# A transformer block: reciprocal norms as a power of -1/2 on GpSimd, and the score mask written into PSUM by ScalarE

## The chip, the cores and the metric

The kernel runs on one core of one Trainium2 chip. The metric is device time in microseconds of one execution: the median over the runs shown is 5096.99 us (3 runs, 5094.6 to 5105.19).

## What is computed

The input x has 2 sequences of 1024 tokens of width 128. Four blocks add to it in turn: a causal attention in three passes (a), a stack of six layers, a causal attention with a positional bias (b), and the same stack of six layers again. So twelve layers run in all, and most of the time is theirs. One layer, cut to what the change touches:

```python
q = l2norm(q) * qs;  k = l2norm(k) * ksc          # t / max(norm(t), 1e-12), 16 heads of 64
q = q*cos*scale + rotate_half(q)*sin*scale         # k alike, with 1/scale
sim = einsum(q, k) * 8                             # windows of 32 queries by 64 keys
sim = where(mask, -max, sim); attn = softmax(sim)
x = attn @ v @ Wo + x
xn = (x - mu) / sqrt(var + 1e-5) * g + bln         # layer norm over 128
x = (a * gelu(gate)) @ W2 + b2 + x                 # a, gate = split(xn @ W1 + b1)
```

## The kernel before, in words

Every engine has its own program, written out by hand; semaphores order them. Each engine works strictly in the order of its program, so what stands behind a wait waits too.

The layers run as a software pipeline over **turns**. A layer has 16 turns, one per tile of 128 tokens (`TILES`), and the loop `Fori(0, DEPTH - 1)` goes over layers without draining. In turn i an engine does pieces of several tiles: the projection of tile i+3 or i+4, the transposes of tile i+2, the scores of tile i+1, the mixing of tile i. Four tiles make a **chunk** of 512 tokens for the layer norm and the feed-forward part. In this text, the turn in which a chunk's statistics are made (`chunk_at(i, 6, ...)`, lines 1191 to 1210, 1366 to 1385, 1560 to 1575) is the **norm turn**; the three turns after it hold the three GELU parts; in the next norm turn the chunk's output is added to the stream. Four turns make a **cycle**; there are 4 cycles in a layer and 48 in the program.

What the steps of one turn do, engine by engine, as far as the change touches them:

- TensorE (lines 1259 to 1278): `mix(i-1, 1)`, `project_qk(i+3, 1)`, in a norm turn `ln_mean(i)`, in the turn after it `ln_spread(i)`, then `transpose_q(i+2)`, `score(i+1)`, `transpose_k(i+2)`, `gate`, `project_qk(i+4, 0)`, `transpose_p`, `project`, `mix(i, 0)`, `value_rows`, `other`, `output`. `score` first multiplies the identity with the mask (line 1112, two products of 512 columns, which start the accumulation in banks 4 and 5) and then adds 64 small products to it (line 1118). `other` (line 1222) waits for ScalarE's GELU. `ln_spread` (line 1218) waits for VectorE's diagonal matrix and for `out_done`, the addition of the last chunk's output to the stream.
- ScalarE (lines 1398 to 1416): `take_mixed(i-1, 1)` (line 1354), `square_qk(i+3, 1)` (line 1296), `place_q`, `place_k`, `exponentials(i+1)` (Exp, line 1344), `square_qk(i+4, 0)`, `place_p`, `deviations(i+3)` (Sqrt over 128x32 sums of squares, line 1378), `ln_deviation(i)` (Sqrt, line 1385), `gelu(i)` (line 1396), and copies. Exp, Sqrt and Gelu each need another function table, and the compiler puts a table load before each change.
- VectorE (lines 1610 to 1625): `take_mixed(i-1, 1)` (line 1543), `ln_centre`, `ln_scale`, `rotate_qk(i+3, 1)`, `subtract_maxima`, `sum_qk(i+3, 1)` (line 1503), `sums`, `rotate_qk(i+4, 0)`, `reciprocal_norms(i+3)` (a maximum with 1e-12, line 1511, and a reciprocal, line 1513), `ln_factors(i)` (a reciprocal, line 1571, and the diagonal matrix, line 1573), `take_projected`, `take_mixed(i, 0)`, `sum_qk(i+4, 0)`, `product`, `stream(i)` (lines 1606 and 1607; it counts `out_done`).
- GpSimd (lines 1461 to 1468): `add_rotated(i+3, 1)` (line 1435), `normalise(i+1)` (line 1452), `scale_to_unit(i+3, 0)` and `(i+3, 1)` (line 1443; each waits for the reciprocal norms), `add_rotated(i+4, 0)`.

`causal` (lines 266 to 854) runs the two attention blocks; eight times in the program it makes a layer norm with a Sqrt on ScalarE (line 793) and a reciprocal on VectorE (line 674) in the middle of a stream of exponentials.

Of the kernel before, what the change touches and what calls it, by code (L numbers as in the profile page):

```python
# [24 lines left out]
ALU = mybir.AluOpType  # L25
# [3 lines left out]
P = 128  # L29
# [3 lines left out]
QT = SEQ // P  # L33
# [60 lines left out]
def build(nc, t, out, scratch):  # L94
    with ExitStack() as ctx:
# [18 lines left out]
        eps_col = sb("eps_col", [P, 1])  # L114
        lnc = sb("lnc", [P, SEQ])
# [133 lines left out]
        with nc.Block() as block:  # L249
# [7 lines left out]
            @block.gpsimd  # L257
            def _(pool):
                nc.gpsimd.memset(mean_w[:], 1.0 / P)
                nc.gpsimd.memset(ones_w[:], 1.0)  # L260
                nc.gpsimd.memset(eps_col[:], LN_EPS)

# [3 lines left out]
        def causal(kind):  # L266
# [62 lines left out]
            with ExitStack() as local:  # L329
# [127 lines left out]
                with nc.Block() as block:  # L457
# [191 lines left out]
                    def _(dve):  # L649
# [97 lines left out]
                    def _(act):  # L747
# [33 lines left out]
                        def beside(what, u, x):  # L781
# [29 lines left out]
                    def _(pool):  # L811
# [36 lines left out]
                        for g in STEPS:  # L848
                            for s in range(12):
# [3 lines left out]
                                elif one and one[0] == "project":  # L853
                                    split_projected(one[1], one[2])
                            quad_values(g - 1)

        def layers(call):
            with ExitStack() as local:
                def lb(name, shape, dt=F32):
# [23 lines left out]
                rn = lb("rn", [P, 2, LH])  # L883
                qt_ = lb("qt", [P, 2, LH // 2, P])
# [17 lines left out]
                lin = sem("l_in")  # L902
                IN = {n: sem("l_" + n) for n in ("wq_in", "wk_in", "sc_in", "wv_in", "w1_in", "w2_in")}
                N = {n: sem("l_" + n) for n in (
                    *(what + of for what in "qk" for of in ("_ready", "_squared", "_summed", "_read", "_rotated", "_unit", "_turned", "_placed")),
                    "sd_done", "rmax_done", "rn_done", "s_ready", "mx_done", "s_read", "exp_done", "sum_done", "rl_done", "p_done", "p_turned", "p_placed",
# [105 lines left out]
                with nc.Block() as block:  # L1012
# [21 lines left out]
                    def _(pe):  # L1034
                        def program(L, turns, final):
# [22 lines left out]

                            def transpose_q(t):
# [9 lines left out]
                                turn_over("q", qkn[:, 0, :])  # L1069
# [30 lines left out]
                            def score(t):  # L1100
# [3 lines left out]
                                if t >= 2:  # L1104
                                    pe.wait_ge(*done("y_read_a", 2 * t - 2))
                                    pe.wait_ge(*done("y_read_v", 2 * t - 2))
                                elif t:
                                    pe.wait_ge(*done("s_read", t))
                                pe.wait_ge(*done("q_placed", t + 1))
                                pe.wait_ge(*done("k_placed", t + 1))  # L1110
                                for x in range(2):
                                    nc.tensor.matmul(ps[:, 4 + x, :], identb[:],
# [632 lines left out]
```

## Time and profile before

| | |
|---|---|
| median of the runs | 5096.99 us |
| the profiled execution: its time, its span | 5103.52 us, 5101.7 us |
| TensorE busy | 4634.5 us (91%) |
| VectorE busy | 3759.8 us (74%) |
| ScalarE busy | 3283.4 us (64%) |
| GpSimd busy | 2202.9 us (43%) |
| ScalarE's table loads in the layers | 520, 1283 ns each |

Busy shares are means over the whole span. The layers hold the stretches from about 1060 to 2780 us and from about 3230 to 5090 us; the rest is the causal attention and the changeovers. A row of the timeline gives the start, the time from there to the end of the last of the merged instructions, the engine, the line, the operation with what it writes and reads, and, in brackets, how long the engine sat idle before it and what ended that. Matmul ends are modelled, so the distance from one start to the next is the better measure of what a TensorE piece takes.

### The profile page before, as it was taken

To read this page: it belongs to the slowest core of one execution; us is meant where nothing else is said; L and a number is where in the kernel's file an instruction comes from. 1 tells how busy PE (TensorE), PEld (TensorE's weight loads), DVE (VectorE), ACT (ScalarE), POOL (GpSimd) and SP (SyncE) were. 2 spreads that over 40 slices of the span, in tenths; PEclk is the share of its full clock that TensorE was granted. 3 is DMA by queue.
4 is the path that set the end of the run, shared out by engine and by line. 5 is a ranking of instruction groups with operands and counts; after the bars stand their busy time and mean duration, and the time that the engine had idled before them with its cause. 6 is when DMAs were issued, how large, how long until landed. Compare 5 with 4: busy or idle time off the path is not lost. (4 is left out here: it accounts for less than half of the span.)

```text
span 5101.7 us, 123489 instructions
## 1 busy us (share of the span) xinstructions
PE 4634.5 (91%) x50168; PEld 2740.3 (54%) x50168; DVE 3759.8 (74%) x5802; ACT 3283.4 (64%) x5283; POOL 2202.9 (43%) x1271
## 2 busy tenths in 40 slices
PE   6999988869999999999999599789999999999997
PEld 2333333336666666666666233256666666666664
DVE  4777777157888888888887287268888887888884
ACT  1666666337777777777777146257777777777774
POOL 1111100036656565665654010066566565656551
PEclk6999999679999999999999679689999999999998
DMA  3221120000000000000000120000000000000000
GB/s 78 41 42 37 28 34 3 2 32 10 10 7 19 2 23 2 15 10 15 10 6 2 41 47 2 31 10 10 2 15 10 15 10 14 11 2 23 2 6 9
DMA packets 70037, 87.82 MB, mean 17 GB/s; under 512 B 22533, under 2 KB 44289, under 8 KB 68865
## 3 DMA queue, kind: packets, MB, share of 16 engines
q1 hardware_dynamic: 69448, 79.56, 6.8%
q8 instruction: 421, 6.90, 0.6%
q14 instruction: 168, 1.37, 0.1%
HBM read 65.11 MB, written 13.63 MB: 15 GB/s over the span
## 5 line engine op out<-in xcount | busy, mean ns | idle before, releaser
L1049 PE MATMUL ps<-l_wqk,l_xa 128*128 128x512 f32 x1536 | 768.8, 624 | 51.5 <-DVE l_rs L1495 40.2
L660 DVE TENSOR_REDUCE a_pm<-ps 128x1 f32<-128x512 f32 (+3 forms) x912 | 561.6, 657 | 203.3 <-PE ps L560 198.3
L1156 PE MATMUL ps<-l_yb,l_mh 128*128 128x256 f32 x3072 | 710.0, 381 | 0.0
L757 ACT ACTIVATE a_pt<-ps 128x512 f32<-128x512 f32 x864 | 475.0, 600 | 327.1 <-PE ps L566 324.7
L1452 POOL TENSOR_TENSOR l_pn<-l_pe,l_rl 128x1024 f32<-128x1024 f32 x192 | 365.6, 1904 | 616.5 <-DVE l_rl L1533 613.6
L1156 PEld LDWEIGHTS ps<-l_yb,l_mh 128*128 128x128 f32 x3072 | 564.6, 190 | 71.5 <-issue 2.4
L1296 ACT ACTIVATE l_sq<-ps 128x1024 f32<-128x1024 f32 x384 | 390.2, 1016 | 317.2 <-PE ps L1049 317.2
L1495 DVE TENSOR_TENSOR l_rs<-ps,l_tab 128x512 f32<-128x512 f32 x768 | 491.1, 681 | 0.0
L1049 PEld LDWEIGHTS ps<-l_wqk,l_xa 128*128 128x128 f32 x1536 | 277.6, 194 | 383.7 <-issue 337.0
L1443 POOL TENSOR_TENSOR l_qkn<-l_rc,l_rn 128x1024 f32<-128x1024 f32 x192 | 386.7, 2014 | 203.0 <-DVE l_rn L1513 203.0
L1435 POOL TENSOR_TENSOR l_rc<-l_rc,l_rs 128x1024 f32<-128x1024 f32 x192 | 451.7, 2353 | 44.1 <-DVE l_rs L1495 44.1
L1503 DVE TENSOR_REDUCE l_ss<-l_sq 128x16 f32<-128x1024 f32 x384 | 464.9, 1211 | 2.8
L1140 PE MATMUL ps<-l_ptl,l_xw 64*128 64x256 f32 x3072 | 442.9, 406 | 22.4 <-DVE l_yb L1543 14.9
L1055 PE MATMUL ps<-ident,l_qkn 128*128 128x128 f32 x3072 | 412.4, 278 | 2.2 <-ACT l_qt L1303 2.2
L1055 PEld LDWEIGHTS ps<-ident,l_qkn 128*128 128x128 f32 x3072 | 346.3, 142 | 120.7 <-issue 97.2
L1222 PE MATMUL ps<-l_lnx,l_w 128*128 128x512 f32 (+1 forms) x576 | 319.3, 637 | 94.2 <-ACT l_gl L1396 83.3
L1140 PEld LDWEIGHTS ps<-l_ptl,l_xw 64*128 64x128 f32 x3072 | 269.4, 188 | 243.3 <-issue 137.2
L1354 ACT ACTIVATE l_yb<-ps 128x256 f32<-128x256 f32 x768 | 251.6, 381 | 215.9 <-PE ps L1140 215.6
L1435 POOL TENSOR_TENSOR lnc<-lnc,l_rs 128x1024 f32<-128x1024 f32 x96 | 226.4, 2358 | 326.8 <-DVE l_rs L1495 326.8
L560 PE MATMUL ps<-a_ks,a_qs 48*128 48x128 bf16 (+3 forms) x1728 | 316.7, 288 | 54.7 <-DMA a_ks<-scratch 33.8
L1318 ACT ACTIVATE l_kt<-ps 128x512 f32<-128x512 f32 x384 | 207.9, 594 | 243.3 <-PE ps L1055 243.3
L1543 DVE COPY l_yb<-ps 128x256 f32<-128x256 f32 x768 | 288.7, 418 | 65.7 <-PE ps L1140 40.0
(222 smaller groups left out, 8806.7 us busy)
## 6 DMA issues: line engine op xcount, KB each, us to landing
l_wqk<-in_lWqkv SPq DMA_DIRECT2D x24, 512.0 KB, 3.6
scratch<-a_parts SPq DMA_DIRECT2D x12, 768.0 KB, 4.2
a_qs<-scratch SPq DMA_DIRECT2D x72, 128.0 KB
a_ks<-scratch SPq DMA_DIRECT2D x72, 128.0 KB
l_wvt<-in_lWvT SPq DMA_DIRECT2D x12, 512.0 KB, 5.1
l_wo<-in_lWo SPq DMA_DIRECT2D x12, 512.0 KB, 6.3
l_w<-in_lW SPq DMA_DIRECT2D x12, 341.0 KB, 2.8
scratch<-b_parts SPq DMA_DIRECT2D x4, 768.0 KB, 4.8
```

Of the source, the lines that this page charges most:

```text
L660: nc.vector.tensor_reduce(to, src, AX.X, ALU.max).then_inc(s1_free, 1)
L757: nc.scalar.activation(pt[:, K % 3, n - GROUPS[k][0], :], ps[:, 3 + N2 % 3, :], ACT.Exp).then_inc(s2_free, 1)
L1049: last = nc.tensor.matmul(ps[:, x, :], xa[:, u, o:o + P], wqk[:, a * INNER + x * CH:a * INNER + (x + 1) * CH], start=True, stop=True)
L1055: last = nc.tensor.transpose(ps[:, 2 + x // 4, (x % 4) * P:(x % 4 + 1) * P], src[:, x * P:(x + 1) * P], ident[:])
L1140: last = nc.tensor.matmul(ps[:, 4 + e, w * 256:(w + 1) * 256], xw[rows, t % 2, ww, :], ptl[rows, :, 32 * ww:32 * ww + 32], start=True, sto ...
L1156: last = nc.tensor.matmul(ps[:, 6, 0:2 * P], mh[:, h, :], yb[:, n % 2, h, :], start=h == 0, stop=h == LH - 1, skip_group_check=True)
L1296: nc.scalar.activation(sq[:, a, :].rearrange("p (x n) -> p x n", x=2), ps[:, 0:2, :], ACT.Square).then_inc(N["qk"[a] + "_squared"], 1)
L1435: nc.gpsimd.tensor_tensor(turned(t, a), turned(t, a), rs[:, a, :], ALU.add).then_inc(N["qk"[a] + "_rotated"], 1)
L1443: nc.gpsimd.tensor_tensor(qkn[:, a, :].rearrange("p (h d) -> p h d", d=LD), turned(t, a).rearrange("p (h d) -> p h d", d=LD), rn[:, a, :]. ...
L1452: nc.gpsimd.tensor_tensor(pn[:, :, :], pe_[:, :, :], rl[:].unsqueeze(2).to_broadcast([P, LH, 2 * WIN]), ALU.mult).then_inc(N["p_done"], 1)
L1495: ins = nc.vector.tensor_tensor(dsin[:, :, lo:lo + 32], src[:, :, hi:hi + 32], tab[:, 2 * a + 1, t % QT, lo:lo + 32].unsqueeze(1).to_broad ...
L1503: nc.vector.tensor_reduce(ss[:, a, :], sq[:, a, :].rearrange("p (h d) -> p h d", d=LD), AX.X, ALU.add).then_inc(N["qk"[a] + "_summed"], 1)
```

## The change

It has two parts.

**Power on GpSimd.** ScalarE no longer takes square roots in the layers and in `causal` (it adds eps with Identity). VectorE bounds the sums of squares into a new tile `rmax` and no longer takes the reciprocals. GpSimd raises `rmax` (128x32, once a turn) and the layer norm's variances (128x4, once a cycle; 128x8 in `causal`) to the power -1/2, with a tile of constants as the exponent. The first layer norms of each block (`stream_norm`) keep Sqrt and reciprocal.

**The mask.** ScalarE copies the mask into PSUM banks 4 and 5 before the scores of a tile; TensorE only adds to it. TensorE waits for the mask ahead of the last of its eight transposes of q. `mix` opens its accumulation once per bank, so that the bits that say "add here" are left set, and two products per call set them at first.

```diff
 # causal, VectorE and ScalarE and GpSimd
-                                dve.wait_ge(side_free, number + 1)
-                                nc.vector.reciprocal(rdev, dev).then_inc(rstd_done, 1)
                                 dve.wait_ge(rstd_done, norms(what, u) + 1)
...
-                                nc.scalar.activation(dev, side[:, 0:QT], ACT.Sqrt, bias=eps_col[:, 0:1]).then_inc(side_free, 1)
+                                nc.scalar.activation(dev, side[:, 0:QT], ACT.Identity, bias=eps_col[:, 0:1]).then_inc(side_free, 1)
...
+                                elif one and one[0] in ("var", "var2"):
+                                    pool.wait_ge(side_free, order[one] + 1)
+                                    nc.gpsimd.tensor_tensor(rdev, dev, minus_half[:, 0:QT], ALU.pow).then_inc(rstd_done, 1)
 # layers, TensorE
+                            def scores_may_start(t):
...
+                                pe.wait_ge(*done("mask_placed", t + 1))
+                                pe.wait_ge(*done("q_placed", t + 1))
+                                pe.wait_ge(*done("k_placed", t + 1))
...
-                                turn_over("q", qkn[:, 0, :])
+                                for x in range(8):
+                                    if x == 7:
+                                        scores_may_start(t - 1)
+                                    last = nc.tensor.transpose(ps[:, 2 + x // 4, (x % 4) * P:(x % 4 + 1) * P],
+                                                               qkn[:, 0, x * P:(x + 1) * P], ident[:])
+                                last.then_inc(N["q_turned"], 1)
...
-                                for x in range(2):
-                                    nc.tensor.matmul(ps[:, 4 + x, :], identb[:],
-                                                     lmask[:, t % QT, :].unsqueeze(1).to_broadcast([P, 8, 2 * WIN]),
-                                                     start=True, stop=False, skip_group_check=True)
...
-                                                                ptl[rows, :, 32 * ww:32 * ww + 32], start=True, stop=True)
+                                                                ptl[rows, :, 32 * ww:32 * ww + 32], start=w == 0, stop=True, skip_group_check=True)
 # layers, ScalarE
+                            def place_mask(t):
...
+                                if t >= 2:
+                                    act.wait_ge(*done("y_read_a", 2 * t - 2))
+                                    act.wait_ge(*done("y_read_v", 2 * t - 2))
...
+                                nc.scalar.activation(ps[:, 4:6, :].rearrange("p e (g j) -> p (e g) j", j=2 * WIN),
+                                                     lmask[:, t % QT, :].unsqueeze(1).to_broadcast([P, LH, 2 * WIN]), ACT.Copy).then_inc(N["mask_placed"], 1)
...
                                 take_mixed(i - 1, 1)
+                                place_mask(i + 1)
                                 square_qk(i + 3, 1)
...
-                                deviations(i + 3)
 # layers, GpSimd
+                            def reciprocal_norms(t):
...
+                                pool.wait_ge(*done("rmax_done", t + 1))
+                                pool.wait_ge(*done("q_unit", t))
+                                pool.wait_ge(*done("k_unit", t))
+                                nc.gpsimd.tensor_tensor(rn[:, :, :].rearrange("p a h -> p (a h)"), rmax[:, :, :].rearrange("p a h -> p (a h)"),
+                                                        minus_half[:], ALU.pow).then_inc(N["rn_done"], 1)
+
+                            def ln_factors(i):
...
+                                pool.wait_ge(*done("dev_done", c + 1))
+                                nc.gpsimd.tensor_tensor(rdev[:], dev[:], minus_half[:, 0:4], ALU.pow).then_inc(N["rstd_done"], 1)
...
                                 normalise(i + 1)
+                                reciprocal_norms(i + 3)
                                 scale_to_unit(i + 3, 0)
                                 scale_to_unit(i + 3, 1)
                                 add_rotated(i + 4, 0)
                                 next_table(i + 4, 0)
+                                ln_factors(i)
 # layers, VectorE
-                                nc.vector.reciprocal(rn[:, :, :], rn[:, :, :]).then_inc(N["rn_done"], 1)
+                            def bound_squares(t):
...
+                                nc.vector.tensor_scalar(rmax[:, :, :], ss[:, :, :], 1e-24, None, ALU.max).then_inc(N["rmax_done"], 1)
...
-                                nc.vector.reciprocal(rdev[:], dev[:]).then_inc(N["rstd_done"], 1)
                                 dve.wait_ge(*done("rstd_done", c + 1))
...
-                                reciprocal_norms(i + 3)
-                                ln_factors(i)
+                                bound_squares(i + 3)
                                 take_projected(i)
                                 take_mixed(i, 0)
                                 sum_qk(i + 4, 0)
+                                ln_factors(i)
                                 product(i)
                                 stream(i)
```

How the instructions stand now, at the three places on which the prediction rests. First ScalarE in a turn with a GELU, in a layer after the first (`l_yb` are mixed values, `l_sq` squares, `l_qt` and `l_kt` the transposed q and k, `l_pe` the exponentials, `l_ptl` the transposed probabilities, `l_ss` the sums of squares, `l_gl` the GELU), before:

```order
L1354 ACTIVATE l_yb<-ps 128x8x32 x2
L1296 ACTIVATE l_sq<-ps 128x1024
L1303 ACTIVATE l_qt<-ps 128x1024
L1318 ACTIVATE l_kt<-ps 128x4x128 x2
L1344 ACT_TABLE_LOAD
L1344 ACTIVATE l_pe<-l_pe 128x1024
L1296 ACTIVATE l_sq<-ps 128x1024
L1327 ACTIVATE l_ptl<-ps 128x1024
L1378 ACT_TABLE_LOAD
L1378 ACTIVATE l_ss<-l_ss 128x32
L1396 ACT_TABLE_LOAD
L1396 ACTIVATE l_gl<-ps,l_b 128x512
```

and in the changed kernel:

```order
L1378 ACTIVATE l_yb<-ps 128x8x32 x2
L1319 ACTIVATE ps<-l_lmask 128x1024
L1307 ACTIVATE l_sq<-ps 128x1024
L1327 ACTIVATE l_qt<-ps 128x1024
L1342 ACTIVATE l_kt<-ps 128x4x128 x2
L1368 ACT_TABLE_LOAD
L1368 ACTIVATE l_pe<-l_pe 128x1024
L1307 ACTIVATE l_sq<-ps 128x1024
L1351 ACTIVATE l_ptl<-ps 128x1024
L1413 ACT_TABLE_LOAD
L1413 ACTIVATE l_gl<-ps,l_b 128x512
```

The mask (L1319) stands between the mixed values and the squares; the square root and its table load are gone from between the probabilities and the GELU. In the turn after a norm turn the load before the exponentials goes too, since no other table came between.

Second, GpSimd in a norm turn (`l_pn` are normalised probabilities, `l_qkn` q and k of unit length, `l_rc` and `lnq` rotated q and k, `l_rdev` the layer norm's factors), before:

```order
L1435 TENSOR_TENSOR lnq<-lnq,l_rs 128x1024
L1452 TENSOR_TENSOR l_pn<-l_pe,l_rl 128x1024
L1443 TENSOR_TENSOR l_qkn<-l_rc,l_rn 128x1024
L1443 TENSOR_TENSOR l_qkn<-lnq,l_rn 128x1024
L1435 TENSOR_TENSOR l_rc<-l_rc,l_rs 128x1024
```

and in the changed kernel:

```order
L1452 TENSOR_TENSOR lnq<-lnq,l_rs 128x1024
L1485 TENSOR_TENSOR l_pn<-l_pe,l_rl 128x1024
L1470 TENSOR_TENSOR l_rn<-l_rmax,minus_half 128x32
L1460 TENSOR_TENSOR l_qkn<-l_rc,l_rn 128x1024
L1460 TENSOR_TENSOR l_qkn<-lnq,l_rn 128x1024
L1452 TENSOR_TENSOR l_rc<-l_rc,l_rs 128x1024
L1478 TENSOR_TENSOR l_rdev<-l_dev,minus_half 128x4
```

The norms' power (L1470) stands ahead of the two products with them in every turn; the layer norm's power (L1478) stands last in the norm turn, behind both products and the sum.

Third, VectorE at the end of a norm turn (`l_lns` is the diagonal matrix, `l_xa` the stream, `l_lnx` the chunk that is normalised), before:

```order
L1511 TENSOR_SCALAR l_rn<-l_ss 128x32
L1513 RECIPROCAL l_rn<-l_rn 128x32
L1571 RECIPROCAL l_rdev<-l_dev 128x4
L1573 TENSOR_TENSOR l_lns<-ident,l_rdev 128x512
L1538 REGISTER_ALU
L1543 COPY l_yb<-ps 128x8x32 x2
L1503 TENSOR_REDUCE l_ss<-l_sq 128x16
L1606 SCALAR_TENSOR_TENSOR l_xa<-ps,l_gcols,l_xb 64x512
L1607 SCALAR_TENSOR_TENSOR l_xa<-ps,l_gcols,l_xb 64x512
```

and in the changed kernel:

```order
L1547 TENSOR_SCALAR l_rmax<-l_ss 128x32
L1572 REGISTER_ALU
L1577 COPY l_yb<-ps 128x8x32 x2
L1539 TENSOR_REDUCE l_ss<-l_sq 128x16
L1605 TENSOR_TENSOR l_lns<-ident,l_rdev 128x512
L1638 SCALAR_TENSOR_TENSOR l_xa<-ps,l_gcols,l_xb 64x512
L1639 SCALAR_TENSOR_TENSOR l_xa<-ps,l_gcols,l_xb 64x512
L1572 REGISTER_ALU
L1577 COPY l_yb<-ps 128x8x32 x2
```

The diagonal matrix has moved behind the copy and the sum, and directly ahead of the two additions to the stream and of the next turn's first copy.

## Rows read from the trace of the kernel before

**Rows 1.** Busy time by stretch: the turn after a norm turn, and a cycle's sum.
```profile
core 0: us, PE busy (x) PEld busy (x) DVE busy (x) ACT busy (x) POOL busy (x), PEclk, DMA share, GB/s
3541.92:3559.54 17.62, 17.05 (x205) 11.11 (x203) 15.79 (x24) 13.39 (x20) 9.92 (x6) 1.00 0.10 31
...
sum 69.93, PE 67.90 PEld 44.81 DVE 58.67 ACT 52.44 POOL 47.05; mean PE 16.98 PEld 11.20 DVE 14.67 ACT 13.11 POOL 11.76
```
**Rows 2.** Timeline, TensorE, the turn after a norm turn.
```profile
3543.74 1.02 PE L1218 MATMUL ps<-l_lns,ones_w 128*128 128x512 f32 x2
3544.60 1.04 PE L1055 MATMUL ps<-ident,l_qkn 128*128 128x128 f32 x8
3545.47 0.59 PE L1112 MATMUL ps<-l_lmask,identb 128*128 128x512 bf16 x2
3546.00 1.48 PE L1118 MATMUL ps<-l_kt,l_qt 64*32 64x64 f32 x128
3547.41 1.09 PE L1055 MATMUL ps<-ident,l_qkn 128*128 128x128 f32 x8
...
3556.41 0.44 PE L1097 MATMUL ps<-ident,l_xa 128*128 128x128 f32 x2
3557.42 1.12 PE L1222 MATMUL ps<-l_lnx,l_w 128*128 128x512 f32 x2 [0.57 <-ACT l_gl L1396]
...
3561.36 1.04 PE L1055 MATMUL ps<-ident,l_qkn 128*128 128x128 f32 x8
```
**Rows 3.** Timeline, ScalarE, the second turn after a norm turn.
```profile
3559.66 0.66 ACT L1354 ACTIVATE l_yb<-ps 128x256 f32<-128x256 f32 x2 [0.32 <-PE ps L1140]
3561.56 1.03 ACT L1296 ACTIVATE l_sq<-ps 128x1024 f32<-128x1024 f32 x1 [1.25 <-PE ps L1049]
...
3570.60 1.28 ACT L1378 ACT_TABLE_LOAD   x1
3571.90 0.23 ACT L1378 ACTIVATE l_ss<-l_ss 128x32 f32<-128x32 f32 x1
3572.14 1.28 ACT L1396 ACT_TABLE_LOAD   x1
```
**Rows 4.** Timeline, VectorE, a norm turn and the first copy after it.
```profile
3537.29 0.17 DVE L1511 TENSOR_SCALAR l_rn<-l_ss 128x32 f32<-128x32 f32 x1
...
3537.92 0.69 DVE L1573 TENSOR_TENSOR l_lns<-ident,l_rdev 128x512 f32<-128x512 f32 x1
...
3541.04 0.74 DVE L1606 SCALAR_TENSOR_TENSOR l_xa<-ps,l_gcols,l_xb 64x512 f32<-64x512 f32 x1 [0.63 <-PE ps L1254]
3541.79 0.76 DVE L1607 SCALAR_TENSOR_TENSOR l_xa<-ps,l_gcols,l_xb 64x512 f32<-64x512 f32 x1
3542.58 0.76 DVE L1543 COPY l_yb<-ps 128x256 f32<-128x256 f32 x2
```
**Rows 5.** Timeline, GpSimd, the same norm turn; last row: the turn after it.
```profile
3537.98 2.39 POOL L1443 TENSOR_TENSOR l_qkn<-l_rc,l_rn 128x1024 f32<-128x1024 f32 x1 [0.99 <-DVE l_rn L1513]
3540.34 1.90 POOL L1443 TENSOR_TENSOR l_qkn<-lnq,l_rn 128x1024 f32<-128x1024 f32 x1
3542.20 2.35 POOL L1435 TENSOR_TENSOR l_rc<-l_rc,l_rs 128x1024 f32<-128x1024 f32 x1
...
3556.51 1.90 POOL L1443 TENSOR_TENSOR l_qkn<-l_rc,l_rn 128x1024 f32<-128x1024 f32 x1 [0.99 <-DVE l_rn L1513]
```
**Rows 6.** Groups by line and shape, GpSimd: small products (busy us, mean ns | idle before).
```profile
L954 POOL TENSOR_TENSOR l_tab<-l_base,l_sc 128x256 f32<-128x256 f32 x48 | 34.1, 733 | 0.0
L951 POOL TENSOR_TENSOR l_tab<-l_base,l_sc 128x512 f32<-128x512 f32 x24 | 30.8, 1282 | 241.2 <-SPq L981 241.2
```
**Rows 7.** Groups by line and shape, VectorE: the bound, its reciprocal, causal's reciprocal.
```profile
L1513 DVE RECIPROCAL l_rn<-l_rn 128x32 f32<-128x32 f32 x192 | 67.8, 353 | 6.6
L1511 DVE TENSOR_SCALAR l_rn<-l_ss 128x32 f32<-128x32 f32 x192 | 34.8, 181 | 1.9 <-ACT l_ss L1378 1.9
...
L674 DVE RECIPROCAL rdev<-dev 128x8 f32<-128x8 f32 x8 | 1.6, 203 | 18.4 <-ACT dev L793 18.4
```
**Rows 8.** Groups by line and shape, ScalarE: copies of q and p, causal's exponentials' loads.
```profile
L1303 ACT ACTIVATE l_qt<-ps 128x1024 f32<-128x1024 f32 x192 | 196.3, 1023 | 78.1 <-PE ps L1055 78.1
...
L757 ACT ACT_TABLE_LOAD x8 | 10.3, 1283 | 36.4 <-PE ps L566 36.3
```

More of the change, by code:

```diff
@@ L114, in build @@
         eps_col = sb("eps_col", [P, 1])
+        minus_half = sb("minus_half", [P, 2 * LH])
         lnc = sb("lnc", [P, SEQ])
@@ L1103, in score @@
                                     return
[L1104 to L1110, printed above, removed]
[L1111 to L1114 removed]
+                                if t + 1 >= tiles:
+                                    scores_may_start(t)
                                 for h in range(LH):
@@ L1278, in program @@
                                 output(i)
+                        for x in range(2):
+                            last = nc.tensor.matmul(ps[:, 4 + x, :], identb[:], lmask[:, 0, :].unsqueeze(1).to_broadcast([P, 8, 2 * WIN]), start=True, stop=True)
+                        last.then_inc(written, 1)
                         program(0, BEFORE, False)
@@ L1296, in square_qk @@
                                 nc.scalar.activation(sq[:, a, :].rearrange("p (x n) -> p x n", x=2), ps[:, 0:2, :], ACT.Square).then_inc(N["qk"[a] + "_squared"], 1)
+                            def place_mask(t):
+                                if not 0 <= t < tiles:
+                                    return
+                                if t >= 2:
+                                    act.wait_ge(*done("y_read_a", 2 * t - 2))
+                                    act.wait_ge(*done("y_read_v", 2 * t - 2))
+                                elif t:
+                                    act.wait_ge(*done("s_read", t))
+                                else:
+                                    act.wait_ge(written, call + 1)
+                                nc.scalar.activation(ps[:, 4:6, :].rearrange("p e (g j) -> p (e g) j", j=2 * WIN),
+                                                     lmask[:, t % QT, :].unsqueeze(1).to_broadcast([P, LH, 2 * WIN]), ACT.Copy).then_inc(N["mask_placed"], 1)
                             def place_q(t):
@@ L1371, in ln_square @@
                                 nc.scalar.activation(lns[:], lnx[:], ACT.Square).then_inc(N["squared"], 1)
-                            def deviations(t):
-                                if not 0 <= t < tiles:
-                                    return
-                                act.wait_ge(*done("q_summed", t + 1))
-                                act.wait_ge(*done("k_summed", t + 1))
-                                nc.scalar.activation(ss[:, :, :], ss[:, :, :], ACT.Sqrt).then_inc(N["sd_done"], 1)
                             def ln_deviation(i):
@@ L1384, in ln_deviation @@
                                 act.wait_ge(*done("var_ready", c + 1))
-                                nc.scalar.activation(dev[:], ps[:, 7, 0:4], ACT.Sqrt, bias=eps_col[:, 0:1]).then_inc(N["dev_done"], 1)
+                                nc.scalar.activation(dev[:], ps[:, 7, 0:4], ACT.Identity, bias=eps_col[:, 0:1]).then_inc(N["dev_done"], 1)
                             def gelu(i):
@@ L1569, in ln_factors @@
                                     return
-                                dve.wait_ge(*done("dev_done", c + 1))
-                                nc.vector.reciprocal(rdev[:], dev[:]).then_inc(N["rstd_done"], 1)
                                 dve.wait_ge(*done("rstd_done", c + 1))
```

22 lines of the change are left out of this document (15 added, 7 removed).

## The prediction

> **What bounds the kernel now.** The program is twelve layers of four cycles, so I read one cycle and multiply by 48. The chain that ended last shows only the closing additions, so it says nothing here. The first view is busy time by stretch [rows 1]: a plain cycle of the layers takes 69.93 us, TensorE is busy for 67.90 of it at a granted clock of 1.00, VectorE for 58.67, ScalarE for 52.44, GpSimd for 47.05. So TensorE bounds the layers, and only two things shorten a cycle: work taken from TensorE, and its idle 69.93 - 67.90 = 2.03 us. The second view, TensorE's timeline [rows 2], shows both. The mask's products start at 3545.47 and the scores at 3546.00, so the mask costs 0.53 us a turn. The idle time lies ahead of the feed-forward product that waits for the GELU (0.57 us in this turn). ScalarE's timeline says why the GELU is late [rows 3]: ahead of its own load stand the Sqrt's load and the Sqrt, 3570.60 to 3572.14, 1.54 us.
>
> **What goes.** (a) The mask's products: 4 x 0.53 = 2.1 us a cycle. (b) The wait for the GELU: 1.54 us less ahead of it covers waits of 0.57 to 0.9 us, so all 2.0 us a cycle go. Together 4.1 us a cycle, 48 x 4.1 = 197 us.
>
> **What comes without a cost.** ScalarE's mask copy: the shape of the copy of q, 1.02 us [rows 8]; writing PSUM from a broadcast tile has no row, and I bound it by the mixed values' pair, 0.66 us, and the squares, 1.03 us [rows 3]. It stands where ScalarE waits 1.25 us for TensorE [rows 3], between 3560.3 and 3561.56, so it is hidden; that cover is thin, and gone wherever VectorE's copy of the mixed values, which the mask waits for, is late. VectorE loses the reciprocal (0.35 us a turn [rows 7]), which hid behind TensorE anyway. The two products per call that set the bits are nothing.
>
> **GpSimd's power** has no row, and all hangs on it. From below: a plain product takes 733 ns for 256 columns and 1282 for 512 [rows 6], so 2.14 ns a column and 184 ns fixed, 0.25 us for 32 columns. From above: as long as the longest GpSimd row, 2.35 us [rows 5]; no row excludes more. The nearest row is VectorE's reciprocal of the same 32 columns: 353 ns against 181 for a plain pass [rows 7], 5.4 ns a column more. A power is a logarithm, a product and an exponential; I count three such steps, 16 ns a column: 0.25 + 0.52 = **0.8 us** for 128x32, and 0.26 us for 128x4. By the Trainium skill (GPSIMD Engine Reference, "Performance versus the Vector engine") GpSimd takes about twice VectorE's time on elementwise work, which speaks against the move; an estimate by that page, twice the reciprocal's 353 ns, is 0.7 us, and the sum would then be some 5 us lower.
>
> In an ordinary turn 0.8 us is hidden. Before, the norms were ready for GpSimd 0.5 us after the bound (3537.29 + 0.17 against 3537.98 [rows 4, 5]), and the product that follows ends at 3558.41, 2.95 us ahead of the transposes that read it, 3561.36 [rows 5, 2]. So 3.45 us less the 1.1 us that the turn gets shorter: up to about 2.3 us cost an ordinary turn nothing.
>
> **What the norm turn pays.** The layer norm's power is last in GpSimd's program, and VectorE waits for it with the stream's additions and the next copy queued behind. On the clock of before: bound done 3537.46 [rows 4]; norms' power to 3538.3; two products, 1.86 from start to start [rows 5], to 3542.0; the sum, 2.35, to 3544.4; the layer norm's power to 3544.65; the diagonal matrix 0.69 to 3545.3; two additions, 1.5, to 3546.8 [rows 4]. TensorE stood at `ln_spread`, which needs both, at 3543.74 [rows 2]. (The norm turn's own mask moves both alike.) So TensorE newly waits **3.1 us** in the turn after a norm turn. Then the copy ends 0.75 later at 3547.55, and the mask behind it at 3548.6; TensorE has done `ln_spread` (0.86) and seven transposes (0.76) at 3548.5 and waits 0.1; ScalarE squares and places q until 3550.5, while the scores end at 3548.7 + 1.4 = 3550.1, so the transposes of k wait 0.4; VectorE, nearly 4 us late in its busiest turn (15.79 of 17.62 us [rows 1]), passes on some 0.2 in the next. That is 0.7 more, 3.8 us a cycle, 182 us.
>
> One row of that chain changes. The product at 3537.98 took 2.39 us and its twin at once after it 1.90; the slow one ran beside VectorE's diagonal matrix, 3537.92 to 3538.61 [rows 5, 4]. In the new order nothing of that kind runs there, so I used 1.9; with 2.39 kept, the sum is 48 x 0.49 = 24 us higher. The Trainium skill (SBUF — State Buffer, "Who interferes with whom") says that a VectorE instruction with two SBUF inputs blocks GpSimd's reads, and the diagonal matrix is one; by that rule 1.9 is right, and the trace agrees with it (0.49 us lost to a 0.69 us instruction).
>
> **Causal.** The loads of 1.28 us before and after the deviations go (eight ahead of exponentials [rows 8]), and VectorE's waits for the deviation, 18.4 us in eight [rows 7], shorten by one load each, less a power of about 0.3 us. VectorE and ScalarE do not bound there; I take 4 us off, between 0 and 10.
>
> **The sum.** 48 x (3.8 - 4.1) - 4 = -18 us. The profiled execution took 5103.5 us, so 5085 by it; it stands 6.5 us above the median of the runs, and by the median it is 5097 - 18 = **5079 us**. Nearly all that the change wins it gives back in one turn of four.
>
> How it hangs on the power: 0.1 us more puts 0.1 + 0.0125 us into the norm turn's chain, 48 x 0.11 = 5.4 us. At 0.25 us the result is 5049; at 0.95 it leaves what a measurement of this kernel can tell from no change (0.2%, 10 us); at 1.13 it is 5097; from 1.3 on it is slower.
>
> **Rivals.**
> 1. *The power is slow enough to lose* (1.3 to 2.3 us): the same chain on GpSimd, longer. For it: the upper bound lies there, and no row shows what a power costs. Against: the reciprocal is cheap on VectorE. At 1.8 us: 5079 + 54 = 5133.
> 2. *GpSimd becomes the bound* (over 2.3 us): then each turn's transposes wait for the unit vectors too. At 3.0 us: 5079 + 22 x 5.4 = 5198, and 0.7 in each of 144 other turns, 101: 5300; each further 0.1 about 20 us.
> 3. *The mask is not hidden*: if it takes 1.5 us or starts 0.5 late, ScalarE's squares follow it and 144 turns get up to 0.5 us longer, 72 us: 5150. Against: the gap of 1.25 in every turn.
> 4. *The norm turn's chain is hidden*: VectorE had 11 us idle a cycle; if all the delay went into it, 197 us stay won and the time is 4896. Against: TensorE itself waits for the additions, with nothing behind it to do.
> 5. *The time goes nowhere*: the GELU is held by something else and the mask's time reappears as waits for placed q. 5097.
>
> **Chances.** Forecast with the power from 0.25 to 1.3 us: 0.50 (0.40 of it faster, 0.10 within 0.2%), its own range 5049 to 5110. Rival 1: 0.18; rival 2: 0.15; rival 3: 0.08; rival 4: 0.06; rival 5: 0.03. So faster 0.40 + 0.06 = 0.46, the same 0.10 + 0.03 with rounding 0.14, slower 0.18 + 0.15 + 0.08 = 0.41, less rounding 0.40. The range leaves out rival 4 and the upper part of rival 2 (0.11): 5040 to 5300.
>
> **What would show it.** Right: GpSimd's power near 0.8 us; no mask products on TensorE; no idle time ahead of `other`; 268 table loads in the layers in place of 520 (24 in place of 44 a layer in the loop); VectorE idle some 4 us ahead of the diagonal matrix, released by GpSimd, 48 times; TensorE idle some 3 us ahead of `ln_spread`, released by the additions. Wrong: a power far from 0.8 us; transposes of q that wait for GpSimd in ordinary turns; squares on ScalarE that start later after the mask; a cycle that is short in the turn after the norm turn.

## The result and the profile after

The changed kernel takes **5932.17 us** (median of 4 runs, 5928.39 to 5937.56) against 5096.25 us (4 runs of the kernel before): a ratio of 1.163, 95% interval 1.1618 to 1.1646. It is 836 us slower. The forecast of 5079 us fell, and with it the range of 5040 to 5300. The profiled execution has a span of 5926.4 us, against 5101.7 before.

The page's first part for the kernel after (busy time of each engine); the mean granted clock of TensorE over the span is 0.877, before 0.937:

```profile
PE 4804.5 (81%) x49788; PEld 2868.1 (48%) x49788; DVE 3708.3 (63%) x5554; ACT 3107.5 (52%) x5019; POOL 3279.9 (55%) x1520
```

TensorE is busy 170 us *longer* than before (4634.5), though it has 380 instructions fewer, and idle 1121.9 us in place of 467.2. The groups by line and shape show what GpSimd's power costs (busy us, mean ns | idle before):

```profile
L1470 POOL TENSOR_TENSOR l_rn<-l_rmax,minus_half 128x32 f32<-128x32 f32 x192 | 1044.2, 5438 | 115.2 <-DVE l_rmax L1547 114.1
...
L1460 POOL TENSOR_TENSOR l_qkn<-l_rc,l_rn 128x1024 f32<-128x1024 f32 x192 | 365.2, 1902 | 25.5
...
L1478 POOL TENSOR_TENSOR l_rdev<-l_dev,minus_half 128x4 f32<-128x4 f32 x48 | 48.8, 1017 | 62.5 <-ACT l_dev L1402 62.5
L857 POOL TENSOR_TENSOR rdev<-dev,minus_half 128x8 f32<-128x8 f32 x8 | 13.1, 1640 | 223.0 <-ACT dev L793 223.0
```

5.44 us for 32 columns, 1.64 for 8, 1.02 for 4: (5438 - 1017) / 28 = 158 ns a column and 0.39 us fixed. The forecast had 0.8 and 0.26 us. The stretches of one cycle answer to [rows 1], beginning with a norm turn:

```profile
3974.21:3995.90 21.69, 19.50 (x213) 13.09 (x211) 13.91 (x20) 11.63 (x19) 17.53 (x7) 0.92 0.01 2
3995.90:4023.00 27.10, 18.57 (x202) 12.04 (x201) 16.82 (x25) 11.64 (x18) 15.70 (x8) 0.81 0.06 20
4023.00:4042.50 19.50, 16.97 (x200) 11.43 (x198) 14.06 (x19) 12.93 (x19) 19.25 (x13) 0.91 0.09 29
4042.50:4063.64 21.14, 17.00 (x200) 11.48 (x198) 13.84 (x21) 13.23 (x20) 16.64 (x7) 0.92 0.01 2
sum 89.43, PE 72.04 PEld 48.04 DVE 58.63 ACT 49.42 POOL 69.12; mean PE 18.01 PEld 12.01 DVE 14.66 ACT 12.36 POOL 17.28
```

The cycle takes 89.43 us in place of 69.93, and no engine fills it: GpSimd has 69.12 us of work. What fills it are waits. TensorE's timeline, where [rows 2] stood before:

```profile
4006.41 2.05 PE L1226 MATMUL ps<-l_lns,ones_w 128*128 128x512 f32 x2 [8.53 <-DVE l_xa L1639]
4008.26 1.91 PE L1084 MATMUL ps<-ident,l_qkn 128*128 128x128 f32 x8
...
4027.27 1.58 PE L1084 MATMUL ps<-ident,l_qkn 128*128 128x128 f32 x8 [2.29 <-POOL l_qkn L1460]
4028.78 2.06 PE L1126 MATMUL ps<-l_kt,l_qt 64*32 64x64 f32 x128
...
4048.42 1.94 PE L1084 MATMUL ps<-ident,l_qkn 128*128 128x128 f32 x8 [3.94 <-POOL l_qkn L1460]
```

In the turn after a norm turn it waits 8.53 us for the stream's additions, and in the ordinary turns shown 2.29 and 3.94 us for the scaled queries. Summed over the span, in the view of waits (us, times, longest):

```profile
DVE l_lns L1605 <- POOL l_rdev L1478: 434.6, 48, 10.3
...
PE ps L1084 <- POOL l_qkn L1460: 362.1, 145, 5.5
...
PE ps L1226 <- DVE l_xa L1639: 338.9, 46, 8.5
```

Behind each long wait TensorE is slow as well: eight transposes take 1.91 us that took 1.04 [rows 2]. The stretches around the first of these waits, with the granted clock in the column behind POOL's count:

```profile
4000.00:4006.41 6.41, 0.00 (x0) 0.03 (x1) 2.21 (x4) 0.00 (x0) 4.12 (x3) 0.53 0.00 0
4006.41:4010.10 3.69, 3.69 (x11) 2.22 (x11) 2.21 (x5) 1.97 (x2) 0.00 (x0) 0.50 0.01 2
4010.10:4011.71 1.61, 1.61 (x129) 1.52 (x129) 1.61 (x3) 1.02 (x1) 0.00 (x0) 0.84 0.00 0
4012.00:4020.00 8.00, 8.00 (x42) 5.80 (x42) 7.76 (x11) 5.94 (x7) 4.62 (x3) 1.00 0.22 68
```

TensorE did nothing in the first of these stretches. In the next one it works at 0.50, the lower of its two levels (1.2 GHz of 2.4), then at 0.84 in the mean, and from 4012 on at 1.00.

Why 5.44 us cannot hide, although GpSimd is idle 20 us a cycle, is read from GpSimd's and VectorE's timelines of an ordinary turn. GpSimd:

```profile
4058.60 1.90 POOL L1485 TENSOR_TENSOR l_pn<-l_pe,l_rl 128x1024 f32<-128x1024 f32 x1 [3.82 <-DVE l_rl L1567]
4061.05 5.44 POOL L1470 TENSOR_TENSOR l_rn<-l_rmax,minus_half 128x32 f32<-128x32 f32 x1 [0.55 <-DVE l_rmax L1547]
```

VectorE:

```profile
4052.20 1.22 DVE L1555 TENSOR_REDUCE l_mx<-ps 128x16 f32<-128x1024 f32 x1 [3.80 <-PE ps L1126]
...
4057.01 1.22 DVE L1565 TENSOR_REDUCE l_lsum<-l_pe 128x16 f32<-128x1024 f32 x1 [1.21 <-ACT l_pe L1368]
4058.27 0.25 DVE L1567 RECIPROCAL l_rl<-l_lsum 128x16 f32<-128x16 f32 x1
...
4060.80 0.17 DVE L1547 TENSOR_SCALAR l_rmax<-l_ss 128x32 f32<-128x32 f32 x1
```

It is a **ring**: the transposes of q, the scores, their maxima, the exponentials and their sums, the normalising, the power, the scaled queries, and the transposes of the next turn. Each waits for the one before, since on GpSimd the power stands behind the normalising and on VectorE the bound stands behind the sums and a rotation. What is added to a link above the ring's slack is added to the turn.

### The profile page after: what moved, and what is told of

The parts are those of the page before. It is cut to its first block and busy times, and to the rows that moved or that the text cites. A ratio compares the mean times of both kernels' runs of the same rounds, so it can differ in the third digit from the quotient of the medians.

```text
span 5926.4 us, 122851 instructions
## 1 busy us (share of the span) xinstructions
PE 4804.5 (81%) x49788; PEld 2868.1 (48%) x49788; DVE 3708.3 (63%) x5554; ACT 3107.5 (52%) x5019; POOL 3279.9 (55%) x1520
## 5 line engine op out<-in xcount | busy, mean ns | idle before, releaser
L1470 POOL TENSOR_TENSOR l_rn<-l_rmax,minus_half 128x32 f32<-128x32 f32 x192 | 1044.2, 5438 | 115.2 <-DVE l_rmax L1547 114.1
L1084 PE MATMUL ps<-ident,l_qkn 128*128 128x128 f32 x1536 | 296.4, 357 | 368.6 <-POOL l_qkn L1460 362.1
L1084 PEld LDWEIGHTS ps<-ident,l_qkn 128*128 128x128 f32 x1536 | 245.6, 186 | 535.0 <-issue 515.5
L1452 POOL TENSOR_TENSOR l_rc<-l_rc,l_rs 128x1024 f32<-128x1024 f32 x192 | 452.2, 2355 | 44.8 <-DVE l_rs L1530 44.8
L1555 DVE TENSOR_REDUCE l_mx<-ps 128x16 f32<-128x1024 f32 x192 | 234.8, 1223 | 376.6 <-PE ps L1126 375.9
L1319 ACT ACTIVATE ps<-l_lmask 128x1024 f32<-128x1024 bf16 x192 | 197.2, 1027 | 516.8 <-DVE l_yb L1577 516.5
L1327 ACT ACTIVATE l_qt<-ps 128x1024 f32<-128x1024 f32 x192 | 196.7, 1025 | 482.0 <-PE ps L1084 482.0
L1226 PE MATMUL ps<-l_lns,ones_w 128*128 128x512 f32 x96 | 95.6, 1098 | 353.5 <-DVE l_xa L1639 338.9
## 6 DMA issues: line engine op xcount, KB each, us to landing
l_wqk<-in_lWqkv SPq DMA_DIRECT2D x24, 512.0 KB, 3.6
l_wvt<-in_lWvT SPq DMA_DIRECT2D x12, 512.0 KB, 5.0
l_wo<-in_lWo SPq DMA_DIRECT2D x12, 512.0 KB, 6.8
```

The lines of the kernel that those rows point to most:

```text
L1084: last = nc.tensor.transpose(ps[:, 2 + x // 4, (x % 4) * P:(x % 4 + 1) * P], qkn[:, 0, x * P:(x + 1) * P], ident[:])
L1452: nc.gpsimd.tensor_tensor(turned(t, a), turned(t, a), rs[:, a, :], ALU.add).then_inc(N["qk"[a] + "_rotated"], 1)
L1470: nc.gpsimd.tensor_tensor(rn[:, :, :].rearrange("p a h -> p (a h)"), rmax[:, :, :].rearrange("p a h -> p (a h)"), minus_half[:], ALU.pow). ...
```

## The experiments

All times are medians; ratios are to the kernel before, run beside it on the same chip (its medians there: 5095 to 5100 us). The experiments have the names e1 to e12 by the time of their expectations; here they stand by question.

**Which part: the power with the mask back on TensorE, and the mask alone.** e4 takes `place_mask` out and puts the two products back:

```diff
-place_mask(i + 1)                                   # ScalarE
+nc.tensor.matmul(ps[:, 4 + x, :], identb[:], ...)   # in score(t), x = 0, 1
```

> The changed kernel with the mask back on TensorE, so the power part alone. Theory A: the loss is all in this part, and the mask's half microsecond stands in the chain of each turn that GpSimd now paces: 5960 to 6040. If the mask copy on ScalarE had a share of the loss: under 5900.

Measured: 5991.6 us, 1.175 [1.1734, 1.1774], as expected. e3 keeps the mask on ScalarE and restores square roots and reciprocals:

> The kernel before with the mask part alone (square roots on ScalarE, reciprocals on VectorE, as before). Prediction's term: 0.53 us a turn less on TensorE, 101 us, of which the GELU's waits take some back, since ScalarE keeps its table loads: 5020 to 5050. Rival (the mask is not hidden on ScalarE): 5090 or more.

Measured: 5062.16 us, 0.992 [0.9908, 0.9941], 12 us above the range of the prediction's term and 28 below the rival's. The whole loss lies in the power; the mask's move is a gain of 38 us by itself, where its products alone were put at 101. TensorE's busy time fell by 75 us (4634.5 to 4559.6), and its idle time rose by 37. Half of that rise is the wait for the GELU, first in the kernel before, then in e3:

```profile
PE ps L1222 <- ACT l_gl L1396: 83.3, 123, 1.0
```
```profile
PE ps L1230 <- ACT l_gl L1420: 102.4, 124, 1.2
```

With the square root's load still ahead of it, the GELU is no earlier, and part of the time that TensorE saves it spends waiting there. Another 11.9 us are waits for the mask, which the kernel before has not. Why the busy time fell by 75 us and not by 101 stays open.

**The price: plain products in the power's place.** e1 has `ALU.mult` for `ALU.pow` twice in the layers:

```diff
-minus_half[:], ALU.pow).then_inc(N["rn_done"], 1)
+minus_half[:], ALU.mult).then_inc(N["rn_done"], 1)
-minus_half[:, 0:4], ALU.pow).then_inc(N["rstd_done"], 1)
+minus_half[:, 0:4], ALU.mult).then_inc(N["rstd_done"], 1)
```

> The changed kernel with plain products in place of the two powers in the layers (so the norms and the layer norm's factors are left out; a product with -1/2 stands there). All waits and orders stay. Theory A (the price of the power, 5.44 us for 128x32 and 1.02 for 128x4, is the whole loss): the products take about 0.25 and 0.2 us, the sum of the prediction holds with that price, 5049 us, between 5030 and 5065. Theory B (the new order loses by itself, whatever the power costs): slower than before, over 5100 us. TensorE should still wait some 2.5 us ahead of ln_spread under A, since the layer norm's factor stays last in GpSimd's program.

Measured: 5093.48 us, 0.9992 [0.9982, 1.0001]; the product takes 0.25 us, the small one 0.20:

```profile
L1470 POOL TENSOR_TENSOR l_rn<-l_rmax,minus_half 128x32 f32<-128x32 f32 x192 | 48.3, 252 | 117.3 <-DVE l_rmax L1547 117.3
```

So the price of the power is worth 5932 - 5093 = 839 us, all of the loss. By the two profiles, 224 us of that is TensorE's busy time (4804.5 against 4580.4), the same instructions at a lower clock, and 610 us its idle time (1121.9 against 5092.4 - 4580.4 = 512.0). But the time expected at this price, 5049, was missed by 44 us, and theory A's range by 28. e6 lies between: a power on the queries' 16 columns, a product on the keys' 16.

```diff
-nc.gpsimd.tensor_tensor(rn[:, :, :], rmax[:, :, :], minus_half[:], ALU.pow)   # cut
+nc.gpsimd.tensor_tensor(rn[:, 1, :], rmax[:, 1, :], minus_half[:, 0:LH], ALU.mult)
+nc.gpsimd.tensor_tensor(rn[:, 0, :], rmax[:, 0, :], minus_half[:, 0:LH], ALU.pow)
```

> The changed kernel with the power on the queries' 16 columns alone and a plain product on the keys' 16 (the keys' norms are left out). From 158 ns a column and 0.39 us the pair takes 2.9 + 0.25 = about 3.2 us in place of 5.44. Theory A (a turn hides the power up to a threshold that the prediction put at about 2.3 us; what is above it is paid in every ordinary turn, and the norm turn pays all of it): the ordinary turns pay about 0.9 us, 144 times, 130 us, the norm turn some 2 to 4 us, 48 times, 100 to 190 us, on the 5093 us of the kernel with plain products; that is 5300 to 5420. Rival B (no threshold: every tenth of a us of GpSimd's time is paid alike): half way between 5093 and 5932, 5480 to 5560.

Measured: 5429.52 us, 1.066 [1.0638, 1.0674], 10 us beyond theory A's end and well below B's. Its group and its waits:

```profile
L1471 POOL TENSOR_TENSOR l_rn<-l_rmax,minus_half 128x16 f32<-128x16 f32 x192 | 559.1, 2912 | 0.0
```
```profile
PE ps L1226 <- DVE l_xa L1639: 242.3, 46, 6.2
PE ps L1084 <- POOL l_qkn L1460: 65.3, 64, 3.2
```

At 2.91 + 0.22 = 3.13 us ordinary turns wait 65 us in all, against 362 at 5.44 us and 2 at the products' 0.25: a turn hides part of the price, and by an estimate from the first two, a straight line, the waits begin at about 2.6 us, where the prediction had 2.3. The norm turn pays at any price.

**The place: the layer norm's factor earlier.** e5 is the changed kernel with one call moved on GpSimd:

```diff
 normalise(i + 1)
+ln_factors(i)
 reciprocal_norms(i + 3)
...
 next_table(i + 4, 0)
-ln_factors(i)
```

> The changed kernel with one thing moved: GpSimd makes the layer norm's factor (1.02 us) ahead of the norms' power (5.44 us), behind the normalising of the probabilities; all else as in the change. Theory A (two waits add up: in the three ordinary turns of a cycle TensorE waits for the norms' power through the scaled queries, and in the norm turn VectorE's diagonal waits for the layer norm's power, which stands behind the norms' power and three more steps): the second wait goes, 8 to 9 us of a cycle, and 48 cycles of that are about 400 us; with TensorE's clock recovering in that turn more: 5932 - 400 to 600 = 5330 to 5530. The diagonal's wait of 10.3 us is gone. Rival B (GpSimd's own turn is the bound, whatever stands where in it): the order inside the turn changes nothing, 5880 to 5940.

Measured: 5588.78 us, 1.098 [1.0958, 1.0994]: 343 us of the loss go with the norm turn's wait; A's direction, short of its size by 59 us. The waits ahead of the spread fell from 353.5 us to 4.7, but those for the scaled queries rose from 362.1:

```profile
PE ps L1084 <- POOL l_qkn L1460: 400.2, 170, 5.5
```

e2 makes the same move with the plain products:

> As e1_product, and GpSimd makes the layer norm's factors ahead of the norms' ones, behind the normalised probabilities, in place of last in the turn (norms and factors left out as there). If the norm turn's chain is what takes back the gain, as the prediction has it, the wait ahead of ln_spread goes and the time falls by another 100 to 130 us, to 4920 to 4960. If that chain is hidden anyway: the same as e1_product within 10 us.

Measured: 4991.68 us, 0.979 [0.9775, 0.9809]. The step of 102 us below e1 is within the 100 to 130 expected; the time of 4920 to 4960 was missed, since e1 itself came out 44 us above the sum on which it was built. The spread's group in e1 and in e2:

```profile
L1226 PE MATMUL ps<-l_lns,ones_w 128*128 128x512 f32 x96 | 63.9, 752 | 92.3 <-DVE l_xa L1639 86.9 <-DVE l_lns L1605 5.4
```
```profile
L1226 PE MATMUL ps<-l_lns,ones_w 128*128 128x512 f32 x96 | 50.7, 610 | 8.3 <-DVE l_xa L1639 8.2
```

**The place: the power earlier.** e12 keeps the price and takes the exponentials, their sums and the normalising out of the ring ahead of the power. It moves the layer norm's factor too:

```diff
# GpSimd
-normalise(i + 1); reciprocal_norms(i + 3); scale_to_unit(i + 3, 0); scale_to_unit(i + 3, 1)
+reciprocal_norms(i + 3); scale_to_unit(i + 3, 0); normalise(i + 1); ln_factors(i); scale_to_unit(i + 3, 1)
# VectorE
-sums(i + 1); rotate_qk(i + 4, 0); bound_squares(i + 3)
+bound_squares(i + 3); sums(i + 1); rotate_qk(i + 4, 0)
```

> The changed kernel with the power kept, 5.44 us, and put elsewhere: VectorE bounds the sums as soon as they are there, ahead of the exponentials' sums, and GpSimd makes the norms' power and the scaled queries ahead of the normalising of the probabilities, then the layer norm's factor, then the scaled keys. In the changed kernel a turn is a ring: transposes of q, scores, maxima, exponentials, their sums, the normalising, the power, the scaled queries, the next transposes; GpSimd itself is idle 20 of 89 us in a cycle. Theory A (the ring sets the turn, not GpSimd's load): the power now runs beside the exponentials and their sums, some 4 us earlier, and what is left is GpSimd's own 69 us a cycle against TensorE's 68, with small gaps, 70 to 74 us: 5100 to 5300, and GpSimd busy for over 90% of a cycle. Rival B (the power costs its length wherever it stands in GpSimd's program): no better than with the layer norm's factor moved alone, 5550 to 5650.

Measured: 5249.01 us, 1.030 [1.0275, 1.0321]. The same 192 powers at 5.44 us, and 683 us less than the changed kernel; e5, which moves the layer norm's factor alone, had 343 of that, and e12 is 340 us below e5. TensorE's waits for the scaled queries are 33.4 us in place of 362.1. GpSimd's timeline has hardly a gap in an ordinary turn:

```profile
4025.47 5.44 POOL L1470 TENSOR_TENSOR l_rn<-l_rmax,minus_half 128x32 f32<-128x32 f32 x1 [0.54 <-DVE l_rmax L1547]
4031.05 1.90 POOL L1460 TENSOR_TENSOR l_qkn<-l_rc,l_rn 128x1024 f32<-128x1024 f32 x1
4032.91 1.90 POOL L1485 TENSOR_TENSOR l_pn<-l_pe,l_rl 128x1024 f32<-128x1024 f32 x1
...
4041.44 5.44 POOL L1470 TENSOR_TENSOR l_rn<-l_rmax,minus_half 128x32 f32<-128x32 f32 x1
```

The ring, then, and not GpSimd's load, which is the same (3294.2 us busy against 3279.9), set the changed kernel's turn. Over the last layers GpSimd is busy 1573 of 1958 us, 80% and not the 90% expected: the gaps left are in the turns around the norm turn (4.61 us in one). There TensorE still waits 152.7 us in all ahead of the spread. VectorE's diagonal matrix now runs beside GpSimd's product of the keys and takes 2.24 us in the mean, against 0.69 in the changed kernel:

```profile
L1605 DVE TENSOR_TENSOR l_lns<-ident,l_rdev 128x512 f32<-128x512 f32 x48 | 107.6, 2241 | 158.1 <-POOL l_rdev L1478 158.1
```

**The clock: work in TensorE's waits.** e7 adds products whose results nobody reads:

```diff
+fill(t, 6)       # in transpose_q, ahead of the wait for q_unit
+fill(i + 2, 24)  # in the turn after a norm turn, ahead of ln_spread
```

> The changed kernel with work added on TensorE in its waits: 6 products of 128x512 bf16 with the identity, into a bank that the transposes overwrite, ahead of the wait for the scaled queries in each turn (about 1.6 us at the higher clock), and 24 of them (6.4 us) ahead of the layer norm's spread product in the turn after a norm turn. Their results are never used. Theory A (the waits are paid twice: TensorE's granted clock falls behind each, and the transposes, scores and projections after it take up to twice as long): with TensorE kept busy the transposes after the wait take 1.0 us in place of 1.9, the scores 1.5 in place of 1.9 to 2.1, and though work is added the time falls by 100 to 230 us: 5700 to 5830. Rival B (the slower transposes are a matter of waiting on their operands, not of the clock; only the chain of waits counts): the added work changes nothing or adds its own time: 5920 to 6100.

Measured: 5836.66 us, 1.146 [1.1442, 1.1481]. With 543 us of work added the kernel is 95 us *faster* than the changed one. TensorE's other work takes 5118.3 - 543.2 = 4575 us, e1's 4580 again, so the 224 us were the clock's. First a stretch that begins with the filling and holds a wait of 0.80 us ahead of the transposes; then one that begins behind a wait of 3.99 us, which came after the filling, with its row:

```profile
4016.87:4021.50 4.63, 3.83 (x143) 2.67 (x141) 3.08 (x4) 2.08 (x3) 4.50 (x4) 1.00 0.02 4
3998.15:4002.00 3.85, 3.85 (x136) 3.39 (x136) 0.00 (x0) 1.02 (x1) 3.85 (x2) 0.50 0.00 0
```
```profile
3998.15 1.97 PE L1091 MATMUL ps<-ident,l_qkn 128*128 128x128 f32 x8 [3.99 <-POOL l_qkn L1469]
```

The time stays 7 us above theory A's range. The filling gives back only part of the 224 us: filling and idle time together are 543.2 + 719.0 = 1262 us, where the idle time had been 1121.9, so part of the filling was itself added to the turns. e9 tries the same in e1: 8 products ahead of the spread alone.

> The kernel of the first experiment (plain products in place of the layers' powers: reciprocal norms and layer norm factors are wrong) with 8 products of 128x512 bf16 added on TensorE, about 2 us at the higher clock, ahead of the layer norm's spread product in the turn after each norm turn, where TensorE sat idle for 2.1 us and then ran that turn's first half at the lower level of its clock. Theory A (that stall costs its own time and as much again in the clock behind it): the spread takes 1.0 us in place of 2.0, the transposes and scores behind it their full speed, and the turn gets 3 to 5 us shorter, 48 times: 5093 - 150 to 240 = 4850 to 4945; at the least below 5040. Rival B (the turn is long for another chain, such as the mask's wait or GpSimd's): no change, 5080 to 5120.

Measured: 5089.02 us, 0.9985 [0.9975, 0.9994]; e1 had 0.9992. Theory A fell: I had taken one slow turn of e1's timeline for all 48. In e1 the clock is at its upper level behind a wait of 2.39 us, and near its lower one behind a wait of 2.13:

```profile
3887.30:3890.00 2.70, 2.65 (x70) 1.84 (x73) 1.92 (x4) 1.92 (x3) 0.00 (x0) 1.00 0.01 3
4029.70:4032.00 2.30, 2.27 (x5) 1.13 (x6) 0.42 (x1) 0.00 (x0) 0.00 (x0) 0.52 0.27 76
```

Without the added 83.7 us TensorE's work takes 4631.7 - 83.7 = 4548 us, only 32 less than in e1, and filling and idle time together (83.7 + 452.2 against 512.0) take 24 of them back. In e1, where these waits are 1.9 us in the mean (92.3 / 48), the clock costs little.

**A version that beats both.** In e3 the GELU still waits behind the square root's load, so e8 takes the GELU first in the three turns that have one:

```diff
-deviations(i + 3); ln_deviation(i); gelu(i)
+ln_deviation(i); gelu(i); deviations(i + 3)   # norm turn: as before
```

> The mask on ScalarE as in the change, the norms by square root and reciprocal as before, and in the three turns that have GELUs ScalarE takes the GELU ahead of the norms' square root, so that one table load and the root (1.5 us) no longer stand between the probabilities' copy and the GELU. In the kernel with the mask moved alone (5062 us) TensorE waits about 0.9 us for the GELU in such a turn. Theory A (that wait is what the removed mask products turned into): it goes, and 144 turns of 0.6 to 0.9 us are 90 to 130 us: 4930 to 4980. Rival B (the norms are ready 2.0 us later and TensorE waits for the scaled queries in its place): 5060 to 5200.

Measured: 5225.23 us, 1.026 [1.0236, 1.0282]: a miss, slower than even B allowed. The wait for the GELU went (4.7 us left), but it changed hands: VectorE now stood at the bound, with its copy of the mixed values queued behind it.

```profile
PE ps L1148 <- DVE l_yb L1587: 226.0, 144, 2.4
```

e10 puts the bound and the reciprocal behind that copy in the same three turns:

```diff
-bound_squares(i + 3); take_projected(i); take_mixed(i, 0)
+take_projected(i); take_mixed(i, 0); bound_squares(i + 3)
```

> As the eighth experiment, and in the three turns with GELUs VectorE takes its share of the mixed values and the projected stream ahead of the norms' bound and reciprocal, which there stood in front of them and waited for the later square root. Theory A (in that experiment the wait of TensorE for VectorE's mixed values, 226 us in 144 waits, was that order's): it goes, and with the GELU wait gone too the time comes below that of the mask moved alone (5062): 4930 to 5040. Rival B (the norms are then too late for the scaled queries): 5080 to 5250.

Measured: **5041.24 us**, 0.989 [0.9869, 0.9906], the fastest kernel here that computes the reference, though its time is 1 us above A's range; a new wait has come up:

```profile
PE ps L1148 <- ACT l_yb L1378: 74.7, 108, 1.0
```

e11 went back to e3 and left the mask of every fourth tile on TensorE, where the eighth transpose had waited 0.9 us for ScalarE's:

> The mask moved alone (5062 us), but in the turn after each norm turn, where the eighth transpose waited 0.9 us for ScalarE's mask, the mask stays on TensorE as two products (0.5 us). Theory A (that wait is a cost of the moved mask): 48 turns of 0.3 to 0.9 us, 15 to 45 us: 5015 to 5050. Rival B (the wait is hidden behind the following ones): 5060 to 5090.

Measured: 5080.49 us, 0.997 [0.9955, 0.9985], 18 us above e3 where A had 12 to 47 below; the interval lies above e3's, and the time is in B's range. The wait that A meant to remove was hardly there: I had read it in one turn and counted it 48 times, but over e3's whole span it is

```profile
PE ps L1084 <- ACT ps L1319: 10.1, 10, 1.2
```

The 96 products that came back cost more: TensorE's busy time rose by 22.5 us (4559.6 to 4582.1), and its idle time fell by only 8.6.

## Why the prediction was wrong

1. **The step that failed is the power's price**, "0.8 us for 128x32, and 0.26 us for 128x4". Measured: 5.44 us, above the upper end of 2.35 as well, and 1.02 us. The step counted a power as three passes like VectorE's reciprocal, 16 ns a column; it is 158. The text named this as the number on which all hangs, and said that no row excludes more than 2.35; it then gave 0.15 to all that lies above. The upper bound was no bound: the length of a product of 1024 columns says nothing of what a column of another operation costs. The estimate by the Trainium skill (GPSIMD Engine Reference, "Performance versus the Vector engine"), 0.7 us, fell with it: the rows do not bear out a factor of two against VectorE's reciprocal, 353 ns [rows 7]; the factor is 15.
2. **Rival 2 was the case, by its own arithmetic**: 5300 us at 3.0 us and about 20 for each further 0.1 is 5300 + 24.4 x 20 = 5788 at 5.44 us. Its name was wrong: GpSimd did not become the bound by load, 69 of 89 us; the ring through it did (e12). Its two waits were sized well: 0.1 us more for each 0.1 us beyond 2.3 in ordinary turns would be 3.1 us each, 362.1 / 144 = 2.5 were measured.
3. **The norm turn's chain held.** Forecast: 3.1 us at a power of 0.8 us; with the measured prices the norms' power adds 4.64 us and the layer norm's own 0.76: 3.1 + 4.64 + 0.76 = 8.5 us. Measured: 8.53 in the row shown, 353.5 / 48 = 7.4 in the mean. With plain products it is 2.5 forecast and 1.9 measured in the mean; e2 and e5 show by removal that it is 102 us at the low price and 343 at the high.
4. **The clock was left out.** 224 us of the 839 are instructions that ran slower behind waits (e1 and e7). Rival 2 counted idle time alone; this is more than the 144 us that its sum lacks.
5. **The gain of 197 us was too large.** The mask products, the GELU waits and half of the table loads are gone as forecast (268 loads in the layers in place of 520; the mask's copy 1.027 us, forecast 1.02). But e2, where neither the power nor the norm turn's wait costs, gains 108 us: TensorE's busy time fell by 81 us, where the products had been put at 101, and its idle time by only 32, where 96 had been expected, though 79 of the 83 us of GELU waits are gone. Other waits came in their place, among them those for VectorE's mixed values (25.0 us in e2, 14.9 before) and for the mask (16.4); they do not account for all of it. That is how e1 came out level: 108 us won, 102 paid. Even with the price right, the forecast would have been too low, by 44 us at the products' 0.25 us (5049 against e1's 5093).
6. *The one row of the chain held*: all products of q and k take 1.90 us now. The causal term of 4 us cannot be told in the traces; its power took 1.64 us, not 0.3.
7. Of rival 3 only the late start came: the mask's price is as forecast, but its copy waits for VectorE's 516.5 us in all. TensorE waits for the mask 8.3 us over the span, and with the mask back on TensorE the kernel is 59 us slower (e4), so the late start is not what lost the time.

```profile
L1319 ACT ACTIVATE ps<-l_lmask 128x1024 f32<-128x1024 bf16 x192 | 197.2, 1027 | 516.8 <-DVE l_yb L1577 516.5
```

## What to carry to other kernels

An operation that no row of the trace shows has no upper bound from rows of other operations: price it by itself first, on two sizes, or give the cases beyond the guess the weight of not knowing. An engine with idle time can still set the turn, if the operation lengthens a ring of waits; ask what stands ahead of it on its engine and what waits behind it, and move it to where its operand is first ready: here the places of the two powers were worth 683 us at an unchanged price. When a wait falls on TensorE, add what its clock costs behind the wait. And before a wait or a slow stretch seen in one cycle is multiplied by all cycles, count it over the whole span (e9 and e11 failed by that).

## What was not expected of the hardware

- GpSimd's power takes 158 ns a column of 128 partitions and 0.39 us fixed (1.02, 1.64, 2.91 and 5.44 us for 4, 8, 16 and 32 columns); a product of 32 columns takes 0.25 us.
- TensorE's granted clock is 0.50 behind the waits of 3.99 us (e7) and 8.53 us shown above and 1.00 behind the one of 0.80 us (e7); the length of the wait alone does not decide, as the two rows of e1 show (1.00 behind 2.39 us, 0.52 behind 2.13). In the changed kernel the lower level made the same work 224 us longer.
- VectorE's diagonal matrix takes 0.69 us in the changed kernel and 2.24 in e12, beside GpSimd's product.
- VectorE's bound of 32 columns takes 0.17 us, but 1.32 us where GpSimd's normalising, 4038.78 to 4040.68, lies over it:

```profile
4039.40 1.32 DVE L1547 TENSOR_SCALAR l_rmax<-l_ss 128x32 f32<-128x32 f32 x1
```

The Trainium skill (SBUF — State Buffer, "Who interferes with whom") says that a `tensor_scalar` can need the pair of ports that VectorE shares with GpSimd and then waits out the whole instruction that holds it; the trace agrees, as the row ends at 4040.72, with GpSimd's.
